# Beta diagonals, key scaling and state fading on ScalarE instead of VectorE, in a two-layer kernel

**Profiler page.** One profiled execution on the slowest core, in us unless ns is written; L12 is line 12 of the kernel. 1 busy time (PEld: TensorE's weight loads), 2 busy tenths in 40 slices (PEclk: granted clock), 3 DMA queues, 4 the chain that ended last, 5 costly groups with the idle time before them and its releaser, 6 DMA issues. The chain is left out here.

```text
span 3315.8 us, 84621 instructions
## 1 busy us (share of the span) xinstructions
PE 2482.2 (75%) x36732; PEld 1853.8 (56%) x36732; DVE 2534.7 (76%) x3652; ACT 833.7 (25%) x1371; POOL 5.6 (0%) x29
## 2 busy tenths in 40 slices
PE   2048888888878888888887888888738999542198
PEld 2037666676666676666666676666623444331176
DVE  4698888988888889988898988989554555555844
ACT  1212332223232233322323223232212222102011
POOL 0000000000000000000000000000000000000000
PEclk7567887778877788777787877878758999775599
DMA  0321111121111112111112111111004555100064
GB/s 20 123 61 24 33 25 25 37 54 34 25 25 38 24 30 58 24 38 25 25 34 50 37 24 28 30 24 24 2 1 99 120 120 120 35 6 1 23 231 166
DMA packets 68654, 159.51 MB, mean 48 GB/s; under 512 B 8032, under 2 KB 48624, under 8 KB 56192
## 3 DMA queue, kind: packets, MB, share of 16 engines
q1 hardware_dynamic: 68304, 154.19, 18.7%
HBM read 145.06 MB, written 9.11 MB: 46 GB/s over the span
## 5 line engine op out<-in xcount | busy, mean ns | idle before, releaser
L683 PE MATMUL pW<-pair_r,pair_zt 32*32 32x64 f32 x8192 | 332.4, 238 | 173.8 <-ACT pair_r L827 99.7
L683 PEld LDWEIGHTS pW<-pair_r,pair_zt 32*32 32x32 f32 x8192 | 290.1, 120 | 251.0 <-issue 246.4
L626 PE MATMUL pS<-pair_xr 64*64 64x128 f32 x4096 | 305.1, 301 | 66.7 <-DVE pair_pn L930 47.9
L981 DVE TENSOR_TENSOR pair_tmp<-pair_blk 128x30 f32<-128x30 f32 (+14 forms) x960 | 317.3, 331 | 34.3
L989 DVE TENSOR_TENSOR pair_blk<-pair_blk,pair_tmp 128x30 f32<-128x30 f32 (+14 forms) x960 | 318.2, 331 | 30.9
L626 PEld LDWEIGHTS pS<-pair_xr 64*64 64x64 f32 x4096 | 270.7, 154 | 78.8 <-issue 78.8
L845 ACT ACTIVATE pair_tmp<-pair_pn 32x512 f32<-32x512 f32 x256 | 160.7, 628 | 473.3 <-DVE pair_pn L930 471.0
L930 DVE TENSOR_TENSOR pair_pn<-pS,pair_dd 128x512 f32<-128x512 f32 x256 | 173.8, 689 | 95.8 <-PE pS L626 95.8
L708 PE MATMUL pW<-pair_w,pair_kn 64*64 64x64 f32 x3072 | 177.5, 299 | 74.7 <-ACT pair_w L829 74.7
L720 PE MATMUL pO<-pair_pn,pair_w 64*64 64x64 f32 x4096 | 211.6, 277 | 24.9 <-ACT pair_w L829 24.9
L720 PEld LDWEIGHTS pO<-pair_pn,pair_w 64*64 64x64 f32 x4096 | 198.9, 190 | 29.7 <-issue 29.7
(11 more groups left out here) (354 smaller groups left out, 3852.2 us busy)
## 6 DMA issues: line engine op xcount, KB each, us to landing
pair_arow<-rows_a SPq DMA_DIRECT2D x64, 512.0 KB, 6.2
e_c<-comb SPq DMA_DIRECT2D x64, 512.0 KB, 6.1
pair_grow<-rows_g SPq DMA_DIRECT2D x64, 384.0 KB, 5.3
e_gr<-gates SPq DMA_DIRECT2D x16, 1024.0 KB, 6.3
e_w<-in_fc SPq DMA_DIRECT2D x32, 256.0 KB, 2.8
e_sr<-slotrows SPq DMA_DIRECT2D x16, 512.0 KB, 8.2
e_w<-in_moe SPq DMA_DIRECT2D x33, 192.0 KB, 2.3
pair_cos<-tab_cos SPq DMA_DIRECT2D x16, 256.0 KB, 9.9
```

Source lines behind the costliest of these rows:

```text
L626: last = mm(ps[hs, i, m, :, :], x[:, 1, :], x, start=True, stop=True)
L683: last = mm(pw[rs, m, :], zt[p][rs, c * M + m, :], r[rs, m, :], start=True, stop=True)
L981: v.tensor_tensor(o, blk[:, j + 1:CB, j:j + 1].broadcast_to([P, later, j]), blk[:, j:j + 1, 0:j].broadcast_to([P, later, j]), ALU.mult)\
```

**Timings so far.**

| what | value |
|---|---|
| median of 3 runs | 3313.27 us (3301.15 to 3317.65) |
| profiled execution | 3317.53 us, span 3315.8 us |
| VectorE busy | 2534.7 us, 76% of the span |
| TensorE matmul busy | 2482.2 us, 75% |
| ScalarE busy | 833.7 us, 25%, 1371 instructions |
| 1000 to 1100 us, inside the pair loop | VectorE 86.06 us, matmul 83.08 us, ScalarE 28.07 us, granted clock 0.80 |
| beta diagonals, L904 | 2279 ns each, one per iteration |
| key scaling, L935 | 692 ns, three per iteration |
| state fading, L943 | 684 ns, two per iteration |

**Reference program.**

```
def step(S, inp):
    q_t, k_t, v_t, b_g, b_beta = inp
    S = S * jnp.exp(b_g)[..., None, None]
    kv = jnp.einsum('mbhk,mbhkv->mbhv', k_t, S)
    dv = (v_t[None] - kv) * b_beta[..., None]
    S = S + k_t[..., :, None] * dv[..., None, :]
    o_t = jnp.einsum('mbhk,mbhkv->mbhv', q_t, S)
    return (S, o_t)
```

**Change tried.** Three products of VectorE with a factor per partition and mode become ScalarE activations (Identity with a scale pointer), each over the 64 columns of one mode or one chunk: 32 for the diagonals, 24 for the keys, 16 for the fading, per iteration. The diagonals are made one iteration ahead, in groups of four behind the evictions of chunks 2 and 3; the keys and the second fading come before and between the packings; the first fading follows the copy of the first state. VectorE now waits for the diagonals before its scan and for `xn_done` before rotating.

```diff
+                def chunk_rest(it, c, fill=None):
                     act.wait_ge(S("solved0"), it * 4 + c + 1)
                     cp(w[:, :, :], pw[:, :, :], ACT.Copy).then_inc(S("w_early"), 1)
+                    if fill:
+                        fill(4 * (c % 2))
                     act.wait_ge(S("carried"), it * 4 + c + 1)
                     cp(r[:, :, :], pr[:, :, :], ACT.Copy).then_inc(S("r_late"), 1)
+                    if fill:
+                        fill(4 * (c % 2) + 1)
                     act.wait_ge(S("solved1"), it * 4 + c + 1)
                     cp(w[:, :, :], pw[:, :, :], ACT.Copy).then_inc(S("w_late"), 1)
+                    if fill:
+                        fill(4 * (c % 2) + 2)
+                        fill(4 * (c % 2) + 3)
+
+                def diagonals(n, b, hp, m):
+
+                    if m == 0 and (not isinstance(n, int) or n):
+                        act.wait_ge(S("pn_done"), n * 8)
+                    for c in range(NC):
+                        last = cp(dd[:, m, c, :], a.ident64[:, :], ACT.Identity,
+                                  scale=a.nb[:, bass.ds(b, 1), c, hp, m:m + 1].squeeze(1))
+                    last.then_inc(S("diag"), 1)
+
+                def keys(n, p, c):
+                    act.wait_ge(S("kturn"), n * 3 + c + 1)
+                    for m in range(M):
+                        last = cp(kn[p][:, c, m, :], pk[:, m * DK:(m + 1) * DK], ACT.Identity, scale=dd[:, m, c, C - 1:C])
+                    last.then_inc(S("kn_done"), 1)
+
+                def fade(it, p, c):
+                    if c == 2:
+                        act.wait_ge(S("state_next"), it * 2 + c - 1)
+                    else:
+                        act.wait_ge(S("state_first"), it + 1)
+                    for m in range(M):
+                        last = cp(faded[:, m, :], st[(c - 1) % 2][:, m, :], ACT.Identity, scale=gam[p][:, m, c - 1:c])
+                    last.then_inc(S("faded"), 1)
...
                         cp(st[0][:, :, :], pw[:, :, :], ACT.Copy).then_inc(S("state_first"), 1)
+                        fade(it, p, 1)
                         chunk(it, 1)
                     if nxt:
+                        keys(it + 1, 1 - p, 0)
+                        keys(it + 1, 1 - p, 1)
                         pack_diagonals(it + 1, 1 - p, 0)
+                        keys(it + 1, 1 - p, 2)
+                    if cur:
+                        fade(it, p, 2)
+                    if nxt:
                         pack_diagonals(it + 1, 1 - p, 1)
                     if cur:
                         right_early(it, 2)
                     if nxt:
                         gate_value(it + 1, 1 - p)
+                    fill = (lambda m: diagonals(it + 2, *after, m)) if after else None
                     if cur:
-                        chunk_rest(it, 2)
+                        chunk_rest(it, 2, fill)
...
                     if cur:
-                        chunk(it, 3)
+                        right_early(it, 3)
+                        chunk_rest(it, 3, fill)
...
                 def decays(n, b, hp):
-                    nb = a.nb[:, bass.ds(b, 1), :, hp, :].squeeze(1).rearrange("p c m -> p m c")
-                    v.tensor_tensor(dd[:, :, :, :], bc(bc(a.ident64[:, :], 1, NC), 1, M), bc(nb, 3, C), ALU.mult)\
-                        .then_inc(S("diag"), 1)
-                    dve.wait_ge(S("diag"), n + 1)
+                    dve.wait_ge(S("diag"), n * 8 + 8)
...
                 def rotate_parts(n, p, half):
 
                     ts = slice(half * P, half * P + P)
+                    if half == 0:
+                        dve.wait_ge(S("xn_done"), n + 1)
...
-                def keys(n, p, c):
-                    dve.wait_ge(S("kturn"), n * 3 + c + 1)
-                    v.tensor_tensor(kn[p][:, c, :, :], pk[:, :].rearrange("p (m d) -> p m d", m=M),
-                                    bc(dd[:, :, c, C - 1], 2, DK), ALU.mult).then_inc(S("kn_done"), 1)
-
-                def fade(it, p, c):
...
-                    v.tensor_tensor(faded[:, :, :], st[(c - 1) % 2][:, :, :], bc(gam[p][:, :, c - 1], 2, DV), ALU.mult)\
-                        .then_inc(S("faded"), 1)
```

More of the change, by code:

```diff
@@ L821, in right_early @@
                     cp(r[:, :, :], pr[:, :, :], ACT.Copy).then_inc(S("r_early"), 1)
-                def chunk_rest(it, c):
+                def chunk_rest(it, c, fill=None):
                     act.wait_ge(S("solved0"), it * 4 + c + 1)
                     cp(w[:, :, :], pw[:, :, :], ACT.Copy).then_inc(S("w_early"), 1)
+                    if fill:
+                        fill(4 * (c % 2))
                     act.wait_ge(S("carried"), it * 4 + c + 1)
                     cp(r[:, :, :], pr[:, :, :], ACT.Copy).then_inc(S("r_late"), 1)
+                    if fill:
+                        fill(4 * (c % 2) + 1)
                     act.wait_ge(S("solved1"), it * 4 + c + 1)
                     cp(w[:, :, :], pw[:, :, :], ACT.Copy).then_inc(S("w_late"), 1)
+                    if fill:
[21 more added lines that the diff above has]
+                    last.then_inc(S("faded"), 1)
                 def chunk(it, c):
@@ L862, in body @@
                         gate_value(it + 1, 1 - p)
+                    fill = (lambda m: diagonals(it + 2, *after, m)) if after else None
                     if cur:
-                        chunk_rest(it, 2)
+                        chunk_rest(it, 2, fill)
+                    elif after:
+                        for m in range(M):
+                            fill(m)
                     if after:
@@ L875, in _ @@
                 inverse_norms(0)
+                for m in range(M):
+                    diagonals(0, 0, 0, m)
                 drive(act, body)
@@ L1008, in body @@
                     if cur:
-                        fade(it, p, 1)
                         state_next(it, 1)
@@ L1016, in body @@
                         decayed(nx, np_, 1, 1)
-                        keys(nx, np_, 0)
                         decayed(nx, np_, 2, 0)
-                        keys(nx, np_, 1)
                         decayed(nx, np_, 2, 1)
                         decayed(nx, np_, 3, 0)
-                        keys(nx, np_, 2)
                         decayed(nx, np_, 3, 1)
-                    if cur:
-                        fade(it, p, 2)
                     if nxt:
```

**After the run.** Run time went up by 5.2%.

The changed kernel takes 3495.18 us (median; 3469.88 to 3500.49) against 3313.85 us of the kernel before in the same comparison: a ratio of 1.0525, 95% interval 1.05 to 1.0549, some 181 us slower.

A forecast was written before the change was run, and what follows sets the result against it. The prediction took the wait that ends last at each place, among three engines, as the bound, not busy share. ScalarE's late queue costs 6.7 us x 31, about 207 us more: 3520 us, between 3410 and 3610.

The forecast's parts named there:

- VectorE's 5.7 us per iteration bring little, since it waits for TensorE there.: Diagonals, key scalings and fadings leaving VectorE, some 5.7 us per iteration, stand mostly at existing waits; little comes back.
- The diagonals and the first fading fit between the evictions.: On ScalarE, the diagonals (10 us) and first fading lie in gaps between evictions and should mostly fit.
- ScalarE owes 15.5 us before chunk 2.: From turned keys at 1228.6, three key scalings, two packings and second fading precede chunk 2's right_early: 1244 at the earliest.
- the 320 estimated: One ScalarE activation of 64 columns with a pointer was put at 0.32 us, 23 us per iteration for 72.
- TensorE's chunks run as fast as before, only later.: TensorE's chunk 2 was forecast to start some 7 us later; no change in its speed was mentioned.
- The late packing and the late chunk 2 both set the end.: Chunk 2 some 7 us later and VectorE's inversion, awaiting the second packing, some 6 us later both set the iteration's end.
- 6.7 us per iteration: Forecast loss in each of 31 iterations preparing a next pair, about 207 us more in all.

**Why the prediction was right, and where its steps were off.**

The main cause: between the turned keys and chunk 2, the third of the four chunks, ScalarE is given 7.3 us of new work (three key scalings of 1.75 us and a fading of 2.04) where it had 4.8 us of idle time, and the eviction (the copy out of PSUM) that starts chunk 2 is last in its queue. That eviction comes 3.43 us later (20.91 us after the iteration's first product of keys and queries, for 17.48), TensorE idles 3.23 us for 0.29, the granted clock in chunk 2 drops from 0.95 to 0.55, and VectorE, in the middle of its inversion, waits for that chunk's state product. Each iteration takes 74.57 us for 69.14, and 31 of these 5.43 us make 168 of the 181 us lost. With ScalarE's order alone changed, so that this eviction goes ahead of the fading and the second packing (the copy of diagonal blocks that the inversion needs), the kernel took 3379.42 us instead of 3495.18. Of the 4.13 us per iteration that this gave back, some 2.2 lie between the first product and the inversion's end; the other 1.93 lie in the opening stretch, from the inversion's end to the first product, where the granted clock was 0.77 for 0.70 for a reason that stays open.

- *VectorE's 5.7 us per iteration bring little, since it waits for TensorE there.* Right. With the diagonals alone taken off VectorE the kernel took 3303.98 us, 0.25% less than before. With all of it gone, VectorE waits at chunk 1's state_next 3.24 us more per iteration, where it had 2.96 us less to do, and its waits for the products of keys and queries grow from 95.8 to 218.4 us in all.
- *The diagonals and the first fading fit between the evictions.* Right: with the diagonals on ScalarE and the rest back on VectorE nothing was lost, while with keys and fadings alone on ScalarE the kernel took 3478.2 us. In both runs with the diagonals on ScalarE, the evictions behind them still wait for TensorE, 0.18 to 1.57 us on average; so does the one behind the first fading, 1.38 us.
- *ScalarE owes 15.5 us before chunk 2.* The mechanism held, the size did not. A 64-column activation with a scale pointer takes 330 to 359 ns, near the 320 estimated, but eight of them in a row take 1.75 us from PSUM and 2.04 us from SBUF, not eight times the one: after the first, each costs 0.20 us ((1.75 - 0.33) / 7) or 0.24. The queue was 12.4 us (three times 1.75, twice 2.53, once 2.04), and chunk 2 was 3.4 us late, not 7. The Trainium skill, "ScalarE: Activation LUTs", section "What ACT_TABLE_LOAD costs", gives 186 ns + 0.833 ns per column, 93 ns per pointer and an overlap of 93 ns between activations in a row; an estimate from this page is 332 ns for one and 239 ns for each that follows. The trace agrees for SBUF (0.24 us) and is lower for PSUM (0.20 us).
- *TensorE's chunks run as fast as before, only later.* This was assumed and not said, and it is the second error, of the other sign. With the same late eviction but TensorE kept busy in the gap by products that nobody uses, the clock in chunk 2 was 0.93 and the kernel took 3403.02 us, 92 us less. Of the 3.02 us per iteration that this gave back, 2.50 lie between the first product and the inversion's end, 78 us over 31 iterations; these hang on the clock that falls in the gap. The lower level, 0.50 in the slowest iterations, is 1.2 GHz of 2.4. The Trainium skill, "TensorE: Matmul & The Clock Gate", section "What's actually happening", says that "the default state is throttled, and activity releases the throttle"; the trace agrees, as unused products kept the clock at 0.93 where it had been 0.55.
- *The late packing and the late chunk 2 both set the end.* Only the one that ends last does. With the fading moved behind the packing, the inversion began 1.9 us earlier and the kernel took 3487.6 us, its ratio unchanged (1.0526 for 1.0525): VectorE just waited longer at state_next. Once chunk 2 was early or fast, the packing became the limit: with TensorE kept busy the inversion still began 2.10 us later than before the change (20.85 us for 18.75), and 31 of these, 65 us, are most of the 89 us that this run still lost.

So 6.7 us per iteration were forecast and 5.43 measured, from a delay twice too long and a drop of the clock left out: the mechanism was right, but that the sum came so close is partly luck. The trace of before shows how near the two ends were. There the state product of chunk 2 ended 1.28 us ahead of its state_next on average (0.52 to 2.17 in single iterations), and the packing moved that state_next back by 2.17 us. So a delay of chunk 2 by 3.43 us alone would have about used up the slack (1.28 + 2.17 = 3.45), and the two would have ended level. The 2.56 us that chunk 2 takes longer at the low clock made it the last to end, and that drop could not be read from the trace of before, where the clock in chunk 2 was 0.95.

**What to carry to other kernels.**

Moving work to an engine that is mostly idle is judged by the stretch where it lands: add up what the receiving engine owes between the event that releases the new work and the next eviction that another engine waits for, and put that eviction first in its order. A gap opened on TensorE can be charged twice, once as a wait and once as a lower clock in the products behind it: here behind 3.23 us of idle time the clock was 0.55, and behind 0.66 us it was 0.93. A wait that gets shorter gives nothing if the same engine then waits longer at the next one; look for the wait that ends last.

**What the runs showed of the hardware that was not expected.**

- Activations in a row overlap by 0.10 to 0.13 us: one of 64 columns with a pointer takes 0.33 to 0.36 us, eight take 1.75 us from PSUM and 2.04 us from SBUF.
- The granted clock in chunk 2 against TensorE's idle time ahead of it, means over 31 iterations: 0.95 after 0.29 us, 0.93 after 0.66 us, 0.85 after 1.32 us, 0.55 after 3.23 us. In the third case single iterations lie between 0.66 and 1.00.
- Three products per iteration whose result is not used made the changed kernel 92 us faster.
- The stretch from the inversion's end to the next iteration's first product varies with the granted clock, although TensorE has the same products in it: over the runs its mean goes from 24.20 us at a granted clock of 0.67 to 21.97 us at 0.77, and in the trace of the changed kernel single iterations lie between 17.8 and 27.6 us, the shorter ones at the higher clock. What sets the clock there was not isolated, so 0.5 to 1.9 us per iteration of what single experiments gained can come from it.
